# A kernel's attention stage: four of seven shifted copies of the keys made by transfers instead of by TensorE

**Trace summary.** How to read it: one execution, slowest core, us unless ns; L and a number is a source line. 1 busy time by engine, 2 the same in 40 slices (tenths; PEclk the granted TensorE clock), 3 DMA queues, 4 the chain that set the end, 5 groups by cost and what they waited for, 6 DMA issues and landing times. The chain is left out here.

```text
span 1426.6 us, 22549 instructions
## 1 busy us (share of the span) xinstructions
PE 1052.3 (74%) x7056; PEld 768.2 (54%) x7056; DVE 1127.4 (79%) x1966; ACT 509.6 (36%) x1023; POOL 591.4 (41%) x444
## 2 busy tenths in 40 slices
PE   5546554564405998999578989989889998477776
PEld 4445543443302446777246666767666776365554
DVE  7879996954597777999698787979797989377776
ACT  4366666200044463333112323333423333133332
POOL 0200000008900157774454535261707081877775
PEclk9878887557757999999889999999999999789998
DMA  8245554998234014553247676867676777277665
GB/s 281 67 177 201 214 198 127 291 333 312 83 119 162 16 59 145 178 180 126 103 133 231 185 234 199 241 191 235 206 220 192 238 215 226 90 212 219 213 207 158
DMA packets 244963, 264.66 MB, mean 186 GB/s; under 512 B 22016, under 2 KB 229248, under 8 KB 242816
## 3 DMA queue, kind: packets, MB, share of 16 engines
q1 hardware_dynamic: 195808, 191.27, 43.1%
q10 hardware_dynamic: 36768, 38.54, 8.1%
q0 software_dynamic: 12288, 33.57, 7.4%
HBM read 166.57 MB, written 96.73 MB: 185 GB/s over the span
## 5 line engine op out<-in xcount | busy, mean ns | idle before, releaser
L1727 POOL TENSOR_TENSOR j_acc<-j_acc,j_pr 128x1024 f32<-128x1024 f32 x80 | 191.2, 2391 | 13.2 <-DVEq L1796 1.4
L1607 PEld LDWEIGHTS j_hp<-j_xT,j_wa 128*128 128x128 f32 x1280 | 157.1, 194 | 9.6 <-issue 5.8
L1607 PE MATMUL j_hp<-j_xT,j_wa 128*128 128x128 f32 x1280 | 157.8, 277 | 0.7 <-issue 0.6
L1880 POOL DMA_INDIRECT m_gt<-slots_out,GIDX x128 | 137.4, 1073 | 41.3 <-issue 38.7
L1107 POOL DMA_INDIRECT slots_in<-g_xr,SIDX x108 | 119.1, 1103 | 65.0 <-issue 64.3
L1727 POOL TENSOR_TENSOR j_acc<-j_pr 128x1024 f32<-128x1024 f32 x8 | 18.8, 2350 | 272.1 <-DVEq L1796 272.1
L1632 PE MATMUL j_slot<-K,SH 128*128 128x512 f32 x224 | 116.1, 636 | 20.6 <-DVE j_prod L1757 11.8
L1765 DVE TENSOR_REDUCE j_sc<-j_prod 128x32 f32<-128x1024 f32 x104 | 127.7, 1228 | 3.6
L1632 PE MATMUL j_slot<-V,SH 128*128 128x512 f32 x224 | 113.7, 627 | 19.1 <-DVE j_pr L1788 14.9
L559 PE MATMUL c_vtp<-ident,c_v 128*128 128x128 f32 x256 | 44.4, 346 | 86.2 <-DVE c_v L486 86.2
L1681 ACT COPY j_ob<-j_op 128x512 f32<-128x512 f32 x80 | 47.0, 587 | 165.5 <-PE j_op L1619 165.5
(11 more groups left out here) (301 smaller groups left out, 2428.0 us busy)
## 6 DMA issues: line engine op xcount, KB each, us to landing
j_wa<-in_L_ffn_W_dram SPq DMA_DIRECT2D x320, 128.0 KB
slots_in<-zero SPq DMA_DIRECT2D x20, 1024.0 KB, 5.9
j_xs<-slots_in SPq DMA_DIRECT2D x80, 256.0 KB, 3.3
j_wb<-in_L_ffn_W_dram SPq DMA_DIRECT2D x160, 128.0 KB, 2.7
slots_out<-j_ob ACTq DMA_DIRECT2D x80, 256.0 KB, 3.1
v_powers<-c_v SPq DMA_DIRECT2D x16, 1024.0 KB, 4.0
e_table<-padded_taps SPq DMA_DIRECT2D x32, 512.0 KB, 7.3
e_table<-v_powers SPq DMA_DIRECT2D x32, 512.0 KB, 6.4
```

The source lines that it names most:

```text
L1607: last = pe.matmul(hp[b][:, i, own], WA[b][:, t, i, d, :], xT[b][:, d, own], start=(d == 0), stop=(d == KD - 1))
L1727: pool.tensor_tensor(dst, first[:], PR[n % NPR][:], ALU.add).then_inc(folded, 1)
L1880: pool.indirect_dma_start(gt[b][:, n, :], None, o_dram, bass.IndirectOffsetOnAxis(GIDX[:, j, n:n + 1], 0)).then_inc(got[b], 16)
```

**Timings so far.**

- time, median of 3 runs: 1434.22 us (1431.34 to 1437.69)
- the profiled execution: 1428.41 us, its span 1426.6 us
- PE busy: 1052.3 us (74%)
- VectorE (DVE) busy: 1127.4 us (79%)
- GpSimd (POOL) busy: 591.4 us (41%)
- key moves by TensorE, L1632 from K: 224 instructions, 116.1 us busy
- value moves by TensorE, L1632 from V: 224 instructions, 113.7 us busy
- moved by DMA: 264.66 MB, mean 186 GB/s

**Task.**

```python
def _ripple(x, Wqkv, Wo, conv_w):            # heads H = 8, width d = 32, s = 4096 tokens
    q, k, v = jnp.split(x @ Wqkv, 3, axis=-1)
    ...
    offsets = jnp.concatenate([jnp.zeros((1,), jnp.int32), (2 ** jnp.arange(n_pow)).astype(jnp.int32)])
    pos = jnp.arange(s, dtype=jnp.int32)[:, None] - offsets[None, :]
    valid = pos >= 0
    kg = kh[:, :, jnp.clip(pos, 0)]
    vg = vh[:, :, jnp.clip(pos, 0)]
    sc = jnp.einsum('bhsd,bhskd->bhsk', qh, kg) / np.sqrt(d)
    sc = jnp.where(valid[None, None], sc, -jnp.inf)
    w = jax.nn.softmax(sc, axis=-1)
    tele = jnp.einsum('bhsk,bhskd->bhsd', w, vg)
    ...
```

**Change tried.** Of the seven far key offsets, those of 64, 128, 512 and 2048 tokens (2, 4, 16 and 64 partitions) are copied from K to four new SBUF tiles `j_kf` by transfers that GpSimd issues. The copies of head 0 are issued at the start of the stage, after VectorE has cleared the first 64 partitions of the four tiles and ahead of GpSimd's scatters; those of head h+1 are issued when the scores of head h are complete, ahead of GpSimd's additions of head h. VectorE then takes each of these products as one instruction from SBUF. TensorE moves only the offsets 32, 256 and 1024 of the keys, and all seven of the values.

```diff
--- before.py
+++ after.py
@@ -1461,6 +1461,10 @@
     STEPS = 2 * NO
     NEAR = OFFSETS.index(NJ)
     HALF = NJ // 2
+    BY_DMA = [64, 128, 512, 2048]
+    BY_PE = [o for o in OFFSETS if o >= NJ and o not in BY_DMA]
+    NK, NV = 2 * len(BY_PE), 2 * (NO - NEAR)
+    PER_HEAD = NK + NV
     NSLOT = 3
     NPR = 6
     TAIL = 6
@@ -1490,17 +1494,31 @@
     def due(steps, t):
         return [g for g in range(NGR) if steps[g] == t]
 
+    def shift_of(n):
+
+        h, m = n // PER_HEAD, n % PER_HEAD
+        if m < NK:
+            return h, 0, BY_PE[m // 2], m % 2
+        return h, 1, NJ << ((m - NK) // 2), m % 2
+
     def half_step(n):
 
-        u = n // 2
-        return STEPS * (u // 14) + NO * (u // 7 % 2) + 2 * (u % 7)
-
-    HALVES = 2 * 14 * NH
+        h, which, o, hf = shift_of(n)
+        return STEPS * h + NO * which + ORDER.index(o)
+
+    def half_of(h, which, o, hf):
+
+        if which:
+            return PER_HEAD * h + NK + 2 * (OFFSETS.index(o) - NEAR) + hf
+        return PER_HEAD * h + 2 * BY_PE.index(o) + hf
+
+    HALVES = PER_HEAD * NH
 
     with Core(nc) as k:
         PR = [k.sb(f"j_pr{i}", [P, NJ, DH]) for i in range(NPR)]
         prod, acc = k.sb("j_prod", [P, NJ, DH]), k.sb("j_acc", [P, NJ, DH])
         lead = [k.sb(f"j_lead{i}", [P, HALF + NJ, DH]) for i in range(2)]
+        KF = [k.sb(f"j_kf{i}", [P, NJ, DH]) for i in range(len(BY_DMA))]
         mx = k.sb("j_mx", [P, NJ])
         far = k.sb("j_far", [P, NO - NEAR, NJ])
         WA = [k.sb(f"j_wa{b}", [P, 2, 2, KD, HM]) for b in range(2)]
@@ -1525,6 +1543,8 @@
         sent, scattered = [k.sem(f"j_sent{b}") for b in ring], k.sem("j_scattered")
         vl, led = k.sem("j_vl"), k.sem("j_led")
         moved, taken, wrapped = (k.sem(f"j_{n}") for n in ("moved", "taken", "wrapped"))
+        blank = k.sem("j_blank")
+        kf_in = [k.sem(f"j_kf_in{i}") for i in range(len(BY_DMA))]
         shifted, exped, weighed, folded = (k.sem(f"j_{n}") for n in ("shifted", "exped", "weighed", "folded"))
 
         def columns(hf):
@@ -1621,15 +1641,15 @@
 
                 def move(n):
 
-                    u, hf = n // 2, n % 2
-                    h, src, i = u // 14, (K, V)[u // 7 % 2], u % 7
+                    h, which, o, hf = shift_of(n)
+                    by = o // NJ
                     if n >= NSLOT:
                         pe.wait_ge(taken, n - NSLOT + 1)
-                        before = n - NSLOT
-                        if before % 14 == 1:
-
-                            pe.wait_ge(wrapped, before // 14 + 1)
-                    pe.matmul(slot[n % NSLOT][:], SH[:, SHIFTS[0] - (1 << i):SHIFTS[0] - (1 << i) + P], src[:, h, columns(hf), :],
+                        ph, pw, po, phf = shift_of(n - NSLOT)
+                        if po == NJ and phf:
+
+                            pe.wait_ge(wrapped, 2 * ph + pw + 1)
+                    pe.matmul(slot[n % NSLOT][:], SH[:, SHIFTS[0] - by:SHIFTS[0] - by + P], (K, V)[which][:, h, columns(hf), :],
                               start=True, stop=True).then_inc(moved, 1)
 
                 n = 0
@@ -1655,7 +1675,7 @@
 
                 def keep_wrap(h, which):
 
-                    n = 28 * h + 14 * which + 1
+                    n = half_of(h, which, NJ, 1)
                     act.wait_ge(taken, n + 1)
                     act.copy(lead[which][:, 0:HALF, :], slot[n % NSLOT][:]).then_inc(wrapped, 1)
                     act.copy(lead[which][:, HALF:HALF + NJ, :], (K, V)[which][:, h, :, :]).then_inc(led, 1)
@@ -1705,6 +1725,12 @@
 
             @block.gpsimd
             def _(pool):
+                def fetch_keys(h):
+                    for i, o in enumerate(BY_DMA):
+                        pool.dma_start(KF[i][o // NJ:P, :, :], K[0:P - o // NJ, h, :, :]).then_inc(kf_in[i], 16)
+
+                pool.wait_ge(blank, 1)
+                fetch_keys(0)
                 for n, j in enumerate(range(SENT_EARLY, NJ)):
                     pool.wait_ge(row_in[n % RING], 16 * (n // RING) + 16)
                     for i in range(TOPK):
@@ -1716,6 +1742,9 @@
                 pool.sem_inc(scattered, 1)
 
                 for h in range(NH):
+                    if h + 1 < NH:
+                        pool.wait_ge(shifted, h + 1)
+                        fetch_keys(h + 1)
                     for i in range(1, NO):
                         n = NO * h + i
                         pool.wait_ge(weighed, n + 1)
@@ -1746,17 +1775,24 @@
 
                     return a[:, h, :, :] if o == 0 else lead[which][:, HALF - o:HALF - o + NJ, :]
 
+                for kf in KF:
+                    last = ve.memset(kf[0:SHIFTS[0], :, :], 0.0)
+                last.then_inc(blank, 1)
                 by_token = SC[:].rearrange("p s j -> p j s")
                 for h in range(NH):
                     for pos, o in enumerate(ORDER):
                         s, q = OFFSETS.index(o), Q[:, h, :, :]
-                        if o >= NJ:
+                        if o in BY_DMA:
+                            i = BY_DMA.index(o)
+                            ve.wait_ge(kf_in[i], 16 * h + 16)
+                            link(ve.tensor_tensor(prod[:], q, KF[i][:], ALU.mult))
+                        elif o >= NJ:
                             for hf in range(2):
-                                n = 28 * h + pos + hf
+                                n = half_of(h, 0, o, hf)
                                 ve.wait_ge(moved, n + 1)
                                 ve.tensor_tensor(prod[:, columns(hf), :], q[:, columns(hf), :], slot[n % NSLOT][:],
                                                  ALU.mult).then_inc(taken, 1)
-                            ve.wait_ge(taken, 28 * h + pos + 2)
+                            ve.wait_ge(taken, n + 1)
                         else:
                             if o == 1:
                                 ve.wait_ge(wrapped, 2 * h + 1)
@@ -1783,11 +1819,11 @@
                         dst = PR[i % NPR]
                         if o >= NJ:
                             for hf in range(2):
-                                n = 28 * h + 14 + pos + hf
+                                n = half_of(h, 1, o, hf)
                                 ve.wait_ge(moved, n + 1)
                                 ve.tensor_tensor(dst[:, columns(hf), :], slot[n % NSLOT][:], w[:, columns(hf), :],
                                                  ALU.mult).then_inc(taken, 1)
-                            ve.wait_ge(taken, 28 * h + 14 + pos + 2)
+                            ve.wait_ge(taken, n + 1)
                         else:
                             if o == 1:
                                 ve.wait_ge(wrapped, 2 * h + 2)
```

**Predicted.** VectorE's sequence was taken to set the stage's length, with TensorE holding it up only in places. 1434 - 4 (products, small waits) + 4 (start) + 4 (later copies) gave some 1438 us, 8 times in 10 between 1425 and 1454.

**Outcome.** New time over old: 1.0076, so slower.

The changed kernel took 1444.23 us (median of 5 executions, 1441.23 to 1446.89) against 1434.22 us before (1431.34 to 1437.69). The ratio is 1.0076, with a 95% interval of 1.0054 to 1.0098, so it is slower by about 10 to 11 us. Ratios and their intervals are taken from undisturbed executions alone and not as quotients of the medians, so the two can differ, here 1.0076 against 1.0070 and in the experiments by up to 0.0024. The profiled execution took 1444.23 us, its span was 1442.5 us.

The account below looks back on a forecast made before the run.

Parts of the forecast that it names:

- TensorE's freed time would not help: Key phase: VectorE hardly waits for TensorE there; most of its 21.3 us wait for key moves, at head starts, remains.
- Cheaper products and small waits: Key phases: SBUF products at 1.22 us against 1.29 from PSUM save about 2 us, small waits 2 us more.
- The start: Stage start: four issues cost 4 us and more, partly covered, leaving about 3 us, plus about 1 us of clearing.
- The copies against the experts' loads: Value-phase openings: 1.75 MB of copies a head fill the DMA engines 5.7 us, costing 0.5 us a head, 4 us in all.
- The way to 1420 us: Value phase: TensorE enters without arrears, half the head-start and value-phase waits go; over 0.5% faster had chance 0.15.

**Why the prediction was right in its range and wrong in a term.**

The prediction was 1438 us, between 1425 and 1454, from 4 us saved, 4 us for the start and 4 us for the later copies; measured were 1444.23 us. The time lies in the range, but the likeliest outcome, no change beyond 0.5% (chance 0.50), did not come: the kernel was slower by 0.76%, an outcome that had a chance of 0.35.

- **TensorE's freed time would not help, as VectorE waits for it at the start of a head and in the value phase.** Right. VectorE's wait for key moves went from 21.3 to 19.6 us, and 2.43 us of wait at the start of head 2 stayed of 2.72.
- **Cheaper products and small waits, 4 us.** Right: the eight key phases became 3.3 us shorter (1.2 and 2.1), with 1.22 us for a product from SBUF.
- **The start, 4 us.** Somewhat too much in the sum, and put together wrongly. Clearing, put at 1 us, took four times 0.91 us and made VectorE's first product 2.3 us late. The four issues, put at 0.97 us each, took 2.24 us together; that the first scatter still went 4.3 us later, as foreseen, was luck, since the wait for the clearing filled the gap. The two delays overlap and do not add: the first gate came at 744.13 instead of 741.76 us, and head 1 began 2.4 us later (754.68 against 752.31).
- **The copies against the experts' loads, 0.5 us a head, 4 us in all.** This is the term that was mis-sized; the mechanism was right. The value phases of heads 0 to 6, each opened by a burst, became 13.6 us longer in sum, 6.8 us of it in head 6 alone and between -0.3 and 2.2 us in the others. The prediction took the length of a burst, 5.7 us of full engines, and put 0.5 us a head on its effect without working that out. It did not ask how TensorE's fixed order passes a late load on: the value moves stand behind the experts' products. Not all of the 13.6 us is the copies' bytes, as the next step shows.
- **The way to 1420 us, TensorE entering the value phase without arrears.** It did not come. VectorE's wait for value moves grew from 18.4 to 30.1 us. The sum also had no term for a loss without the later bytes. With 128 bytes of each 4096-byte row for heads 1 to 7 this wait was 24.4 us and the seven value phases were 7.0 us longer than before, with copies for head 0 only 22.6 us and 3.6 us. TensorE's granted clock in the stage was 0.91 and 0.92 in these two, 0.96 before; that the clock is the reason was not tested apart.

The main cause of the measured outcome is the bytes of the later heads' copies, 1.75 MB a head, on DMA engines that were already at a share of about 0.66. With the same transfers issued in the same places but 128 bytes of each 4096-byte row, the kernel took 1.0003 times the time before (0.9973 to 1.0032); with half of each row 1.0033 (1.0005 to 1.0061); with whole rows 1.0076 (1.0054 to 1.0098). With no copies at all after head 0 the ratio was 1.0039 (1.0015 to 1.0063), so the bytes account for 0.4% to 0.7% of the time by the middle values, about 5 to 10 us; the first of these two distances is hardly clear of the noise, the second is. With the copies made and nobody using them, TensorE doing its old work, the ratio was 1.0115, so the transfers alone are enough for a loss, without the missing key moves and without any use of the copies. The path is seen in head 6: the four copies were issued at 1143.66 us beside the weights' load of 1143.06, the DMA engines were full, the load's last packets landed at 1154.53 us, TensorE began the experts' products 0.09 us later, after 4.37 us idle and at a lower clock, and VectorE waited 6.86 us for the value move behind them. Of the 80 loads of a group's first weights the longest took 6.2 us before and 14.2 us after, six of them over 8 us; with the narrow copies the longest took 5.8 us.

That the copies compete although GpSimd and SyncE issue from queues of their own agrees with the Trainium skill, page "DMA: Bandwidth & Descriptors", section "Issuing engines are not separate DMA queues": transfers of every issuing engine run on the same 16 DMA engines and interleave. The rows that bear on it are SyncE's two issues, 5.24 us beside whole copies and 0.86 us beside narrow ones.

A burst is not the condition. With the whole copies spread between GpSimd's additions the value phases lost nothing to them (175.0 us in sum, as without later copies), the key phases grew from about 300 to 313 us, and the kernel took 1.0128 times the time before. Copies of 128 bytes a row spread the same way took 1.0061 (1.0038 to 1.0084), so about 0.7% is again the bytes. Whether the spread placement costs anything of its own is open: the same narrow copies issued together, ahead of GpSimd's first addition, took 1.0003, but VectorE's stage was 540.0 us long with them spread and 539.5 us with them together. Open too is what the rest of the edit costs: with copies of head 0 only the ratio was 1.0039, with narrow copies for the later heads 1.0003, and the intervals overlap. And open is whether the cost grows evenly with the bytes, as the interval with half of each row allows every case.

**What to carry to other kernels.**

Before work goes from an engine to transfers, read the DMA share of that stage and find who waits for the loads already there. At a share of 0.66, the 12 MB of seven heads' copies cost about 5 to 10 us of 1434 although the copies themselves were never late: the price was paid by another stream, through an engine that runs everything in one fixed order. And relieving an engine is worth only what its follower waits for in that phase, here 2 of 21 us.

**What the runs showed of the hardware that was not expected.**

VectorE's products of two SBUF operands slow down while GpSimd adds. Start of head 1 in the kernel after, VectorE and GpSimd:

```profile
760.97 3.31 DVE L1800 TENSOR_TENSOR j_prod<-Q,K 128x1024 f32<-128x1024 f32 x1
...
763.34 3.16 POOL L1756 TENSOR_TENSOR K<-j_acc,j_pr 128x1024 f32<-128x1024 f32 x1
...
765.58 2.01 DVE L1788 TENSOR_TENSOR j_prod<-Q,j_kf 128x1024 f32<-128x1024 f32 x1
...
769.22 1.22 DVE L1800 TENSOR_TENSOR j_prod<-Q,j_lead 128x1024 f32<-128x1024 f32 x1
```

The same product takes 3.31 and 2.01 us while GpSimd is adding and 1.22 us once it has ended, and GpSimd's own addition took 3.16 us instead of 2.35. The Trainium skill, page "GPSIMD Engine Reference", section "1. Specifications", names an SBUF interface shared with VectorE, with contention for VectorE instructions that have two SBUF inputs; these rows agree. In sum the key products from SBUF took 8.6 us more than 1.23 us each in the kernel after and 6.0 us more before, so the change, which makes four more products a head of this kind, lost under 3 us to it. The same products took 11.2 us more with narrow copies and 12.4 us more with head 0's copies only, so the loss varies and can reach 6 us.

TensorE's granted clock over 690 to 1240 us was 0.96 before, 0.91 to 0.92 in every kernel with only three key offsets moved by TensorE, whole, narrow or no later copies alike, and 0.93 with all seven moved beside unused copies. A move of values took 0.627 us in the mean before, 0.650 after, 0.666 with narrow copies and 0.669 with head 0's copies only. TensorE's key moves fell from 116.1 to 51.0 us of busy time, 65.1 us less, but its busy time in all only from 1052.3 to 1007.8 us, 44.5 us less; the rest went back in products and moves that took longer.
